# One scan over four tiles for five of the eight groups in the first chunk of a fixed-point selective scan

### What does this kernel compute?

```python
def fp_step(y_prev):
    x_tilde = (x - y_prev) @ W_mix.T + y_prev
    bc = _shift1(y_prev) @ W_bc.T
    Bt = bc_normalize(B0 + bc[..., :D_STATE])
    Ct = bc_normalize(C0 + bc[..., D_STATE:])
    y = _selective_scan(x_tilde, delta, A, Bt, Ct, D)   # h = exp(dt*A)*h + dt*u*B;  y = h.C + D*u
    return layer_norm(y)
...
y_star = jax.lax.fori_loop(0, FP_ITERS, lambda i, y: y + STEP * (fp_step(y) - y), y0)   # 8 times
...
y = fp_step(y_star)
```

### What does the change do?

Groups 0, 1, 3, 6 and 7 are scanned, in the passes of the first chunk from the second to the last, by one instruction of 1024 steps over two PSUM banks. It waits for both banks' inputs and signals both pairs at its end, and the steps that stood after a tile of the group follow it. `decay` is laid out with four tiles of a group side by side, and in the first chunk the first column of the tiles 1, 2 and 3 of each group is zeroed (before: of tiles 1 and 3), so that one run over the group starts each tile anew.

```diff
@@ -52,6 +52,7 @@
     (7, 8, 9, 13, 16, 18, 20, 20, 23)
 PAIRS_0 = tuple(m for m in range(16) if m != 4)
 PAIRS = (0, 1, 2, 3, 12, 13, 14, 15)
+FOURS_0 = (0, 1, 3, 6, 7)
 
 
 A_C, A_END, A_COPY, A_ROOT, A_NORM = (2, 4, 4, 5, 6)
@@ -113,7 +114,7 @@
         dlow = sb("dlow", [RK + 1, TOK])
         delta = sb("delta", [128, NTT, DI])
         xm = sb("xm", [128, NTT, XW])
-        decay = sb("decay", [128, NTILE // 2, NB, 2, T])
+        decay = sb("decay", [128, NG, NB, 4, T])
         yT = sb("yT", [128, NB, 2, T + 1])
         ylast = sb("ylast", [128, EV + 1, NB, 2])
         hcar = sb("hcar", [128, EV, NB, NTILE])
@@ -523,7 +524,7 @@
                 src = ups[:, n, :] if n < 4 else mm[:, n % 2, :]
                 for q in ((0, 1) if n < 8 else (2, 3)):
                     tile = (2 * q + k // 4) * 4 + k % 4
-                    last = A(decay[:, tile // 2, :, tile % 2, :], src.rearrange("p (b t) -> p b t", b=NB), ACT.Exp,
+                    last = A(decay[:, tile // 4, :, tile % 4, :], src.rearrange("p (b t) -> p b t", b=NB), ACT.Exp,
                              scale=Aneg[:, tile:tile + 1])
                 last.then_inc(decay_ok, 1)
 
@@ -891,7 +892,7 @@
                         (D_INVERSE, lambda: inverse(vu)), (D_INPUTS, lambda: v_mixed(vu, b, nth)),
                         (D_DX, lambda: xd_in(mixed_x, b))]
 
-            def scans(u, b, i, static, first=None, after=(), pairs=()):
+            def scans(u, b, i, static, first=None, after=(), pairs=(), fours=()):
 
                 def car(t0, t1):
                     if static:
@@ -902,6 +903,18 @@
                     if first is not None and g in (0, 1, 4, 5):
 
                         dve.wait_ge(decay_ok, first + (4, 8, 0, 0, 12, 16)[g])
+                    if first is None and g in fours:
+
+                        dve.wait_ge(u_ok, u * 16 + 2 * g + 2)
+                        dve.wait_ge(carried, u * 8 + g - 3)
+                        V.tensor_tensor_scan(
+                            hring[:, g % 4, :, :].rearrange("p j t -> p (j t)"), decay[:, g, b, :, :].rearrange("p j t -> p (j t)"),
+                            ups[:, 2 * (g % 2):2 * (g % 2) + 2, :].rearrange("p k t -> p (k t)"), car(4 * g, 4 * g + 1),
+                            ALU.mult, ALU.add).then_inc(scanned, 2)
+                        for place, step in after:
+                            if place // 4 == g:
+                                step()
+                        continue
                     for k in range(2):
                         dve.wait_ge(u_ok, u * 16 + 2 * g + k + 1)
                         if k == 0 and not (first is not None and g < 4):
@@ -911,7 +924,7 @@
                             tile = 4 * g + 2 * k
                             V.tensor_tensor_scan(
                                 hring[:, g % 4, 2 * k:2 * k + 2, :].rearrange("p j t -> p (j t)"),
-                                decay[:, tile // 2, b, :, :].rearrange("p j t -> p (j t)"), ups[:, (2 * g + k) % 4, :],
+                                decay[:, g, b, 2 * k:2 * k + 2, :].rearrange("p j t -> p (j t)"), ups[:, (2 * g + k) % 4, :],
                                 car(tile, tile + 1), ALU.mult, ALU.add).then_inc(scanned, 1)
                             for place, step in after:
                                 if place in (tile, tile + 1):
@@ -920,7 +933,7 @@
                         for j in (2 * k, 2 * k + 1):
                             tile = 4 * g + j
                             last = V.tensor_tensor_scan(
-                                hring[:, g % 4, j, :], decay[:, tile // 2, b, j % 2, :],
+                                hring[:, g % 4, j, :], decay[:, g, b, j, :],
                                 ups[:, (2 * g + k) % 4, (j % 2) * T:(j % 2 + 1) * T],
                                 car(tile, tile + 1), ALU.mult, ALU.add)
                             if j % 2:
@@ -1025,17 +1038,19 @@
                 for b in range(NB):
                     for x, m0 in enumerate((0, 12)):
                         V.tensor_tensor(
-                            hca[:, x, :, 1 - b:EV, b],
-                            hcar[:, 1 - b:EV, b, 2 * m0:2 * m0 + 8].rearrange("p i (m k) -> p m i k", k=2)[:, :, :, 1],
-                            decay[:, m0:m0 + 4, b, 1, 0:1].to_broadcast([128, 4, EV - 1 + b]), ALU.mult).then_inc(hca_in, 1)
+                            hca[:, x, :, 1 - b:EV, b].rearrange("p (g k) i -> p g k i", g=2),
+                            hcar[:, 1 - b:EV, b, 2 * m0:2 * m0 + 8].rearrange("p i (g k o) -> p g k i o", g=2, o=2)[:, :, :, :, 1],
+                            decay[:, m0 // 2:m0 // 2 + 2, b, 1:4:2, 0:1].to_broadcast([128, 2, 2, EV - 1 + b]),
+                            ALU.mult).then_inc(hca_in, 1)
 
             def restart(b, c):
 
-                every = decay[:, :, b, 1, 0:1] if c == 0 else decay[:, :, b, 1, 0:1].rearrange("p (x m) o -> p x (m o)", x=4)[:, 0:4:3, :]
+                every = decay[:, :, b, 1:4, 0] if c == 0 else \
+                    decay[:, :, b, 1:4:2, 0].rearrange("p (x g) k -> p x g k", x=4)[:, 0:4:3, :, :]
                 V.memset(every, 0.0).then_inc(hca_in, 1)
 
             def chunk(c, more):
-                pairs = PAIRS if c else PAIRS_0
+                pairs, fours = (PAIRS, ()) if c else (PAIRS_0, FOURS_0)
 
                 def states():
                     dve.wait_ge(decay_ok, c * 16 + 16)
@@ -1052,15 +1067,15 @@
                     u = c * UC + i * 2
                     m = c * (UC - 1) + i * 2 + 1
 
-                    scans(u + 1, 1, i, False, after=chain(u, 0) + mixed(u + 2, 0, m + 1), pairs=pairs)
-                    scans(u + 2, 0, i + 1, False, after=chain(u + 1, 1) + mixed(u + 3, 1, m + 2), pairs=pairs)
+                    scans(u + 1, 1, i, False, after=chain(u, 0) + mixed(u + 2, 0, m + 1), pairs=pairs, fours=fours)
+                    scans(u + 2, 0, i + 1, False, after=chain(u + 1, 1) + mixed(u + 3, 1, m + 2), pairs=pairs, fours=fours)
                 w = c * UC + UC - 2
                 if more:
                     ln1_stats(c + 1, True)
                 after = chain(w, 0, last=True)
                 if more:
                     after = [(1, lambda: ln1_norm(c + 1, True)), (5, lambda: ln1_mod(c + 1))] + after
-                scans(w + 1, 1, EV - 1, True, after=after, pairs=pairs)
+                scans(w + 1, 1, EV - 1, True, after=after, pairs=pairs, fours=fours)
                 if more:
                     softplus(c + 1, 0, S_STATS)
                 stats(w + 1)
```

### What does the profiler show before the change?

One profiled execution on the slowest core, in us unless ns is written; L12 is line 12 of the kernel. 1 busy time (PEld: TensorE's weight loads), 2 busy tenths in 40 slices (PEclk: granted clock), 3 DMA queues, 4 the chain that ended last, 5 costly groups with the idle time before them and its releaser, 6 DMA issues.

```text
span 2045.3 us, 46943 instructions
## 1 busy us (share of the span) xinstructions
PE 1716.6 (84%) x14448; PEld 1257.8 (61%) x14448; DVE 1863.7 (91%) x3058; ACT 1581.8 (77%) x4193; POOL 1587.5 (78%) x1294
## 2 busy tenths in 40 slices
PE   3788888887899889987898899887888998877984
PEld 2565665654666666655666666655666666655884
DVE  3899999998999999998999999987999999986565
ACT  2888888876888888867888888867888888862453
POOL 0799899884888888875788888874888888862674
PEclk7999999999999999989999999988999999997998
DMA  5000000000000000000000000000000000022113
GB/s 53 1 1 0 0 0 0 0 0 1 2 0 0 0 0 0 0 1 1 2 0 0 0 0 0 0 1 1 2 0 0 0 0 0 0 96 84 28 51 93
DMA packets 58450, 21.25 MB, mean 10 GB/s; under 512 B 38934, under 2 KB 54956, under 8 KB 58380
## 3 DMA queue, kind: packets, MB, share of 16 engines
q1 hardware_dynamic: 55628, 14.74, 3.3%
q0 software_dynamic: 2752, 5.64, 1.1%
HBM read 15.46 MB, written 4.92 MB: 10 GB/s over the span
## 4 chain that ended last, share of the span: by engine, by line
PE 29%; DVE 16%; POOL 12%; issue 9%; ACT 9%; DMA 1%; DVEq 1%; POOLq 0%; SPq 0%; ACTq 0%
PE ups L1376 11%; POOL gring L393 9%; DVE hring L912 7%; PE yps L1353 5%; PE mm L1316 4%; ACT U L480 4%; ACT nrm L544 2%; PE mm L1308 2%; DVE hring L922 2%; DVE U L973 1%; POOL y_rows L441 1%; PE ups L1382 1%; DVE xD L847 1%; POOL U L434 1%; ACT nmr L541 1%
## 5 line engine op out<-in xcount | busy, mean ns | idle before, releaser
L393 POOL TENSOR_TENSOR gring<-hring,crep 128x1024 f32<-128x1024 f32 x576 | 1364.4, 2369 | 236.4 <-DVE hring L922 148.1
L480 ACT ACTIVATE U<-v,Bn 128x256 f32<-128x256 f32 x2176 | 896.2, 498 | 0.0
L912 DVE TENSOR_TENSOR_SCAN hring<-decay,hcar,ups 128x512 f32<-128x512 f32 x663 | 793.6, 1259 | 15.6 <-PE ups L1376 13.6
L1376 PE MATMUL ups<-ident,U 128*128 128x128 f32 x4608 | 726.3, 283 | 14.0 <-ACT U L480 5.2
L1376 PEld LDWEIGHTS ups<-ident,U 128*128 128x128 f32 x4608 | 549.7, 149 | 221.2 <-issue 151.9
L922 DVE TENSOR_TENSOR_SCAN hring<-decay,hcar,ups 128x256 f32<-128x256 f32 x978 | 662.2, 728 | 11.9 <-ACT decay L526 10.0
L1353 PE MATMUL yps<-gring,sel 128*32 128x256 f32 x4608 | 373.0, 394 | 127.8 <-POOL gring L393 125.1
L1353 PEld LDWEIGHTS yps<-gring,sel 128*32 128x32 f32 x4608 | 91.9, 108 | 233.0 <-POOL gring L393 189.1
L1316 PE MATMUL mm<-imix,yT 128*128 128x256 f32 x544 | 129.0, 380 | 0.0
L204 POOL TENSOR_TENSOR U<-v,Bn 128x1024 f32<-128x1024 f32 x16 | 39.4, 2489 | 114.1 <-DVE v L843 114.1
L1382 PEld LDWEIGHTS ups<-ident,hcaT 72*128 72x128 f32 x816 | 124.6, 193 | 0.0
(11 more groups left out here) (244 smaller groups left out, 2127.4 us busy)
## 6 DMA issues: line engine op xcount, KB each, us to landing
decay<-in_We SPq DMA_DIRECT2D x12, 384.0 KB, 7.3
decay<-in_We SPq DMA_DIRECT2D x12, 192.0 KB, 7.1
gring<-y_rows SPq DMA_DIRECT2D x8, 256.0 KB, 4.9
xmid<-in_hidden SPq DMA_DIRECT2D x8, 128.0 KB, 3.0
h_rows<-U SPq DMA_DIRECT2D x4, 256.0 KB, 2.3
out<-xmid SPq DMA_DIRECT2D x8, 128.0 KB, 1.9
U<-h_rows,nx POOLq DMA_INDIRECT x43, 2.8
y_rows<-U,nx POOLq DMA_INDIRECT x43, 2.3
```

The lines of the kernel that those rows point to most:

```text
L393: nc.gpsimd.tensor_tensor(gring[:, g % 4, :, :], hring[:, g % 4, :, :], crep[:, b, q:q + 1, :].to_broadcast([128, 4, T]), ALU.mult).then_i ...
L480: last = A(U[:, q, tt, :, 32 * n:32 * n + 32], v[:, b, tt, :].rearrange("p (k d) -> p k d", k=8), ACT.Copy, scale=Bn[:, b, tt, 4 * q + n:4 ...
L912: V.tensor_tensor_scan(hring[:, g % 4, 2 * k:2 * k + 2, :].rearrange("p j t -> p (j t)"), decay[:, tile // 2, b, :, :].rearrange("p j t -> ...
L1376: last = MM(ups[:, bank, at:at + 128], U[:, q, tt, 4 * blk + j, :], ident[:, :], start=True, stop=not state, is_transpose=True, skip_group ...
```

### How long did it take before?

| what | value |
|---|---|
| median of 3 runs | 2045.2 us (2042.56 to 2046.23) |
| profiled execution: time, span | 2047.11 us, 2045.3 us |
| VectorE (DVE) busy in the span | 1863.7 us (91%) |
| TensorE (PE) busy | 1716.6 us (84%) |
| GpSimd (POOL) busy | 1587.5 us (78%) |
| ScalarE (ACT) busy | 1581.8 us (77%) |
| stretch 50 to 500 us, in the first chunk | DVE 433.69, ACT 382.96, POOL 374.41, PE 373.86 us of 450; granted TensorE clock 0.98 |
| same step of one pass and the next | 253.04 and 275.04 us |

### What was expected?

The prediction took VectorE's loop with the other engines to set a first-chunk pass: group 3 costs 0.25 us, group 6 returns 0.1, so 0.1 us longer over 17 passes, 2 us, about 2046.5 us; range 2041 to 2051.

### Faster or slower?

The kernel needs nearly the same time, 0.25% more.

Over 20 runs of each kernel, the changed kernel took 2051.15 us (2047.56 to 2059.51) and the kernel before 2047.6 us (2042.56 to 2052.41). The ratio is 1.0025, with a 95% interval of 1.0016 to 1.0033: the change makes the kernel slower by 3.3 to 6.8 us. The two medians lie 3.55 us apart, within this interval. The profiled execution had a span of 2049.0 us, against 2045.3.

The account below looks back on a forecast made before the run.

Parts of the forecast that it names:

- The merge saves 0.10 us of VectorE's time: First chunk's scans on VectorE: one of 1024 takes about 2.34 us, two of 512 take 2.43; five merges 0.5 us a pass.
- Groups 7, 0 and 1 give nothing: First chunk's passes: what these merged scans save on VectorE turns into idle time before the statistics.
- GpSimd's way: From group 6's end to the statistics: two GpSimd products of 2.4 us, reduction, copy, transposition; as long as six 512 scans.
- Group 3 costs: Update of y runs 1.1 us later, bc matmuls perhaps 0.25 us later; the mixing slips and group 6 starts 0.25 us later.
- A loop pass becomes 0.1 us longer: First chunk's pass: group 3's delay of 0.25 us less the 0.1 us that group 6 gives back.
- The sum counts 17 passes at 0.1 us each: All 17 first-chunk passes with merged scans: each 0.1 us longer, 2 us together, giving about 2046.5 us.
- The forecast's faster case: TensorE takes the late update without slipping, the statistics' input has slack: 0.3 us a pass gained, 2040 us; over 0.2% faster 0.15.

### Why the prediction missed: right on the loop, wrong on its last pass

The forecast was 2046.5 us, 1.3 us over the 2045.2 known then and so no change beyond 0.2%, with a range up to 2051. Measured were 2051.15 us, at a ratio of 1.0025 (1.0016 to 1.0033). Of the 4.65 us between forecast and measurement, 2.4 are the kernel before itself, whose median was 2045.2 us over three runs and 2047.6 over twenty; the ratio is free of that, and 1.0006 was forecast. The main cause of the slowdown is the last pass of the first chunk, which stands behind the loop: with the merged scans in that pass alone the kernel took 1.0029 of the time before (1.0015 to 1.0043), with them in the loop alone 1.0008 (0.9997 to 1.0018).

- **The merge saves 0.10 us of VectorE's time.** Right for one merged scan that stands alone: a scan of 1024 took 2.334 us, and two of 512 in a row 2.43 us. Four merged scans in a row took 9.15 us and the eight of 512 in their place 9.47, so there a merge saves 0.08.
- **Groups 7, 0 and 1 give nothing, because the statistics wait for GpSimd's way from the end of group 6.** Right but for a little slack: with group 6 alone merged, a loop pass took 21.90 us, with 0, 1, 6 and 7 merged 21.85, against 22.00 before. The three gave 0.05 us of the 0.24 us that they save on VectorE (three times 0.08). From the start of GpSimd's product of group 6 to the statistics it took 6.78 us before, 6.79 with group 6 alone merged and 6.71 with all four, and this 0.07 us was the slack.
- **Group 3 costs, because the update of y comes later and TensorE's work slips with it.** Right: with group 3 alone merged a pass took 22.23 us, 0.23 more. In the changed kernel, counted from the pass's statistics, the update started 1.09 us later than before, the mixing behind it 0.26 us and group 6 0.25 us later, where 0.25 was forecast. The bc matmuls started 0.95 us behind the update's start, as soon as they could; before, it was 1.85 us, of which about 0.9 us was slack that hid part of the delay.
- **A loop pass becomes 0.1 us longer.** Right: 22.08 us instead of 22.00, which made 0.9 us at the end of the loop.
- **The sum counts 17 passes at 0.1 us each.** This is the step that failed. Sixteen are in the loop. The seventeenth carries other work and cost 4.9 us instead of 0.1: the distance between statistics there went from 26.42 to 30.39 us and the next from 26.22 to 27.18. With the merge in that pass alone the same two distances grew by 4.25 us in all. The forecast's faster case, 2040 us, lay below its own range, which began at 2041, and no case of it led up to the 2051 at the other end.

What happened in that pass: the next chunk's rows are normalised by four short VectorE instructions, set after tile 1. When the group became one scan, tile 1 came to mean the end of the group. The same scan's end releases GpSimd's product of the group, and the two met. The first of the four took 2.45 us instead of 0.34 and ended 0.08 us after the product did. TensorE's transposition of these rows stands ahead of its filling of group 1, so the delay went on to everything. With GpSimd's product held back until the four were done, and nothing else changed, they took 1.12 us together instead of 3.22, and the distance fell from 30.39 to 28.12 us: 2.3 of the 4.0 us. The Trainium skill, page "SBUF — State Buffer", section "Who interferes with whom", has the rule behind this: VectorE and GpSimd share one pair of SBUF ports as an exclusive lock, which a VectorE `tensor_scalar` between SBUF tensors may need, and the second to come is blocked for the whole of the other's instruction. This case's traces agree: 2.45 us beside a product of 2.34, 0.34 us without one. Which of the two came first can't be read from them: the record of the normalisation, which lost, starts 0.03 us ahead of the product's.

The remaining 1.7 us of that distance were not separated by a run of their own, but the rows of the kernel with the product held back say where they lie. The pass reached its first group 0.14 us later after the statistics ahead of it. The four instructions now come after a whole group's scan, 0.93 us later than after a pair. From their end to the statistics it took 6.02 us instead of 5.39: group 1 waits for both banks where its first pair could start on one. Before, the first scan of group 1 started 1.10 us after the filling of its two banks began, in the changed kernel 2.01 us after. (In the changed kernel the way from `nx` to the statistics took 6.19 us in all.)

Of the second distance, 26.22 to 27.18 us, the kernel with the product held back and the one merged in the last pass alone both showed 26.63, so 0.4 us come with the merge. For the other 0.55 us the changed kernel's trace has a filling of two banks at 461.25 us that took 1.97 us instead of 1.09, at a granted clock of 0.5, which is the 1.2 GHz level. TensorE had been idle for 1.39 and 0.88 us shortly ahead of it; with the product held back it had been idle as long, and there the same filling ran at 2.4 GHz, as it did with the last pass alone merged. So this part is seen in one execution only, and its cause stays open.

The forecast rests on rows of a loop pass alone. The last pass of the kernel before shows the other work behind tile 1 and tile 5, and VectorE idle for 0.93 us before group 1, where a shorter scan has little to save.

The delay of the first chunk, 5.87 us in the trace at the next chunk's second statistics, is not all in the span, which is 3.7 us longer. The passes of the later chunks' loops are equal (22.75 us in both), but the stretches between the loops vary from one execution to another: one distance in the third chunk was 28.54 us before and 26.98 after, and 26.76 to 28.82 us in the experiments, whose code there is the same. The ratio over many runs, worth 5.1 us with an interval of 3.3 to 6.8, fits the first chunk's loss.

### What carries over to other kernels?

A step that is placed "after tile n" moves when the tiles are merged: list every step behind the merged tiles, the epilogue's too, and ask what else the longer instruction releases at that moment. A pass outside the loop is another schedule, and it needs its own rows. Merge where the engine has no slack and nothing is placed inside the group: with group 3 and the last pass left in pairs, the same idea took 0.9986 of the time before (0.9975 to 0.9998), and by the trace it gained 1.6 us in the first chunk.

### What did the runs show of the hardware?

- A VectorE `tensor_scalar` from SBUF to SBUF whose record began 0.03 us before that of a GpSimd `tensor_tensor` still lost to it: 2.45 us instead of 0.34, in both kernels where they met so. The order of the recorded starts doesn't tell who comes first at such a distance.
- A VectorE `tensor_scalar` that reads PSUM (`hTn`, 455.01 us, two in 0.97 us) ran beside a product that started at 455.17 at the speed it had before (0.97 us).
- A scan of 1024 steps may read its input across two PSUM banks without a loss: 2.334 us, where 1259 ns and 512 further steps at the rate between the 256 and the 512 form make 2.34 us.
